# Three kinds of short products in a language-model tower become 128-row products

**Profiler page.** The page is one execution under the profiler, slowest core; times in us unless marked ns, Lnnn a source line. Parts: engine busy times, 40 slices in busy tenths (PEclk is TensorE's granted clock), DMA queues, the critical chain, the costliest instruction groups (busy, mean ns, idle before and its releaser), DMA issues.

```text
span 1657.9 us, 20001 instructions
## 1 busy us (share of the span) xinstructions
PE 1252.8 (76%) x7510; PEld 858.7 (52%) x7510; DVE 1054.9 (64%) x2119; ACT 559.0 (34%) x767; POOL 227.8 (14%) x308
## 2 busy tenths in 40 slices
PE   3655246559976898769975997599768986699678
PEld 2333124356645575636653764466455755466546
DVE  4678745685577756684677467856676576847423
ACT  3665321334224432423152314242334224232231
POOL 9000102110211020022001111102110201100000
PEclk8777557769997899779986998699879997799779
DMA  8996000000000000000000000000000000000000
GB/s 303 369 380 215 1 0 11 1 0 1 11 10 1 1 12 11 0 1 11 1 11 1 1 11 11 0 1 11 11 1 0 11 11 0 1 1 1 10 1 10
DMA packets 20573, 59.78 MB, mean 36 GB/s; under 512 B 4859, under 2 KB 13988, under 8 KB 16900
## 3 DMA queue, kind: packets, MB, share of 16 engines
q1 hardware_dynamic: 15892, 52.14, 8.7%
q0 software_dynamic: 4592, 6.46, 1.4%
HBM read 55.44 MB, written 3.15 MB: 35 GB/s over the span
## 4 chain that ended last, share of the span: by engine, by line
PE 56%; DVE 23%; issue 8%; DMA 6%; ACT 4%; SPq 1%; POOL 1%; DVEq 0%; ACTq 0%; PEldq 0%; POOLq 0%
PE ps L1047 20%; PE ps L1053 7%; DMA xh<-in_wcat 6%; PE ps L1242 5%; PE ps L1206 5%; PE ps L1132 3%; PE ps L1218 3%; PE ps L1190 3%; DVE ws L797 2%; PE ps L1093 2%; DVE stab L920 2%; PE ps L1055 1%; DVE xh L749 1%; ACT xh L481 1%; DVE big_b L820 1%
## 5 line engine op out<-in xcount | busy, mean ns | idle before, releaser
L1047 PE MATMUL ps<-xh,wcat 128*128 128x512 f16 x1560 | 380.1, 397 | 48.5 <-DVE xh L749 45.5
L1047 PEld LDWEIGHTS ps<-xh,wcat 128*128 128x128 f16 x1560 | 153.5, 101 | 238.6 <-DVE xh L749 51.9
L1093 PE MATMUL ps<-ident,norm 128*64 128x128 f32 (+1 forms) x384 | 69.4, 339 | 168.9 <-DVE norm L701 93.9
L392 POOL TENSOR_TENSOR rstd<-rstd,half 128x4 f32<-128x4 f32 x64 | 69.5, 1085 | 818.0 <-DVE rstd L697 815.1
L582 ACT ACTIVATE big_a<-ps 128x512 f32<-128x512 f32 x96 | 57.3, 597 | 340.8 <-PE ps L1047 340.7
L1053 PE MATMUL ps<-wcat,xh 128*128 128x384 f16 (+3 forms) x1120 | 151.1, 273 | 12.3 <-DVE xh L749 9.0
L1093 PEld LDWEIGHTS ps<-ident,norm 128*64 128x64 f32 (+1 forms) x384 | 51.8, 155 | 183.5 <-DVE norm L701 99.6
L1242 PE MATMUL ps<-down,big_b 128*128 128x192 f32 x768 | 134.9, 328 | 6.6 <-DVE big_b L1012 6.6
L1012 DVE TENSOR_TENSOR big_b<-ps,big_a 128x512 f32<-128x512 f32 x96 | 66.4, 692 | 105.2 <-PE ps L1047 99.1
L1242 PEld LDWEIGHTS ps<-down,big_b 128*128 128x128 f32 x768 | 125.2, 190 | 15.0 <-DVE big_b L1012 10.5
L480 ACT ACTIVATE ps<-ps,ln_cols 128x512 f32<-128x512 f32 (+1 forms) x48 | 35.6, 742 | 286.8 <-PE ps L1093 286.8
(11 more groups left out here) (227 smaller groups left out, 2080.2 us busy)
## 6 DMA issues: line engine op xcount, KB each, us to landing
big_a<-in_embeddings SPq DMA_DIRECT2D x14, 1344.0 KB, 14.3
big_b<-in_embeddings SPq DMA_DIRECT2D x14, 1344.0 KB, 14.1
norm<-in_wcat SPq DMA_DIRECT2D x7, 494.5 KB, 10.2
xh<-in_wcat SPq DMA_DIRECT2D x14, 247.2 KB, 12.7
out<-tok SPq DMA_DIRECT2D x8, 384.0 KB
big_a<-in_lora_a SPq DMA_DIRECT2D x14, 112.0 KB, 15.3
big_b<-in_lora_a SPq DMA_DIRECT2D x14, 112.0 KB, 15.3
down<-in_down POOLq DMA_DIRECT2D x1, 1152.0 KB, 19.4
```

What stands on the lines that cost most here:

```text
L392: nc.gpsimd.tensor_tensor(rstd[s][:, i_out, :], in0, half[:], ALU.pow).then_inc(*q)
L1047: last = nc.tensor.matmul(dst, w, xh[s][0:rows, plane, t0:t1], start=(n == 0), stop=(n == len(terms) - 1))
L1093: last = nc.tensor.transpose(bank[0:chans.stop - chans.start, src[part], t * P:(t + 1) * P], NX[s][:, t, chans], ident[:])
```

**Old kernel.**

- median of 3 runs: 1663.85 us (1662.52 to 1665.6)
- profiled execution: 1659.67 us, span 1657.9 us
- PE busy: 1252.8 us (76%) in 7510 matmul instructions
- DVE / ACT / POOL busy: 1054.9 (64%) / 559.0 (34%) / 227.8 us (14%)
- mean granted TensorE clock: 0.841 of full speed
- line 1218 (W2 products, behind the b2 bias): 71.0 us busy, x384
- chain that ended last, by engine: PE 56%, DVE 23%, issue 8%, DMA 6%, ACT 4%

**Task.**

```python
h = dora_embedding(x)                                    # table normalised by column norms
h = h + rwkv_block(layernorm(h))                         # ends in  x + (sr * y) @ Wo.T, then channel mix
scores = einsum("bsh,eh->bse", x, router_w) + router_b   # layer 0: 8 experts, top 2
...
h2 = gelu(h2 @ W1 + b1) @ W2 + b2                        # layer 1: attention, then this MLP
routing_probs = sigmoid(x @ router_w + routing_bias)     # layer 1: 3 experts, top 2, and a shared one
```

**Patch.** The Wo product of the second channel part uses all 128 rows: the weights get two planes, each with zeros in the rows of the other batch. The biases of both routers and b2 are held as fp16 rows, high and low part on two partitions of a 128-row tile that is zero elsewhere, and a 128 x 128 tile `pick` selects them. DVE prepares these tiles once, in the setup.

```diff
-        wo = sb("wo", [P, 2, C])
+        wo = sb("wo", [P, 3, C])
...
+        bias_w = sb("bias_w", [P, E0 + E1 + C], F16)
+        pick = sb("pick", [P, P], F16)
+        ROUTER0, ROUTER1, B2 = bias_w[:, 0:E0], bias_w[:, E0:E0 + E1], bias_w[:, E0 + E1:E0 + E1 + C]
...
-            (wo[C1:P, 1, :], a["WoT"][P:C, :]), (wu[C1:P, 1, :], a["wu"][P:C, :]),
+            (wo[C1:P, 2, :], a["WoT"][P:C, :]), (wu[C1:P, 1, :], a["wu"][P:C, :]),
...
-            for bias in (experts_b, router0_b[:], router1_b[:]):
+            for bias in (experts_b, router0_b[:], router1_b[:], b2):
                 nc.vector.tensor_scalar(bias, bias, WSCALE, None, ALU.mult).then_inc(proj_dve, 1)
+            nc.vector.memset(wo[C1:P, 1, :], 0.0).then_inc(proj_dve, 1)
+            nc.vector.memset(wo[0:C1, 2, :], 0.0).then_inc(proj_dve, 1)
+            nc.vector.memset(bias_w[:], 0.0).then_inc(proj_dve, 1)
+            nc.vector.memset(pick[:], 0.0).then_inc(proj_dve, 1)
+            dve.wait_ge(proj_dve, 12)
+            for row, w in ((0, 1.0), (32, 1.0), (64, 1.0 / WSCALE), (96, 1.0 / WSCALE)):
+                nc.vector.memset(pick[row:row + 1, :], w).then_inc(proj_dve, 1)
+            split = ((router0_b[:], ROUTER0, 0), (router1_b[:], ROUTER1, 0), (b2, B2, 64))
+            for bias, dst, row in split:
+                nc.vector.tensor_copy(dst[row:row + 1], bias).then_inc(proj_dve, 1)
+            dve.wait_ge(proj_dve, 19)
+            for bias, dst, row in split:
+                nc.vector.tensor_tensor(dst[row + 32:row + 33], bias, dst[row:row + 1], ALU.subtract).then_inc(proj_dve, 1)
...
-                    last = nc.tensor.matmul(dst, ones[0:1, :], bias, start=False, stop=True)
+                    last = nc.tensor.matmul(dst, pick[:], bias, start=False, stop=True)
...
-                        last = nc.tensor.matmul(bank_of(s, t), big_b[s][b * C1:(b + 1) * C1, CHUNK + h * P:CHUNK + (h + 1) * P],
-                                                wo[b * C1:(b + 1) * C1, 1, :], start=False, stop=True)
+                        last = nc.tensor.matmul(bank_of(s, t), big_b[s][:, CHUNK + h * P:CHUNK + (h + 1) * P], wo[:, 1 + b, :],
+                                                start=False, stop=True)
...
-                    nc.tensor.matmul(bank_of(s, k), ones[32:33, :], b2, start=True, stop=False)
+                    nc.tensor.matmul(bank_of(s, k), pick[:], B2, start=True, stop=False)
```

More of the change, by code:

```diff
@@ L99, in lm_tower @@
         proj1 = sb("proj1", [P, 2, (HEADS - HK0) * MF], F16)
-        wo = sb("wo", [P, 2, C])
+        wo = sb("wo", [P, 3, C])
         wvf = sb("wvf", [P, FT, C])
         router0_b = sb("router0_b", [1, E0])
-        bias_rows = sb("bias_rows", [33, C])
-        experts_b, b2 = bias_rows[0:E0, :], bias_rows[32:33, :]
+        bias_rows = sb("bias_rows", [65, C])
+        experts_b, b2 = bias_rows[0:E0, :], bias_rows[64:65, :]
+        bias_w = sb("bias_w", [P, E0 + E1 + C], F16)
+        pick = sb("pick", [P, P], F16)
+        ROUTER0, ROUTER1, B2 = bias_w[:, 0:E0], bias_w[:, E0:E0 + E1], bias_w[:, E0 + E1:E0 + E1 + C]
         b1 = sb("b1", [P, FT])
@@ L680, in _ @@
             dve.wait_ge(norm_dve, NORM_STEPS)
-            dve.wait_ge(proj_dve, 7)
+            dve.wait_ge(proj_dve, 22)
             def half_stats(s, b, x):
@@ L1138, in stage @@
                     for t in range(TILES):
-                        last = by_token(bank[:, 2, t * E0:(t + 1) * E0], halves("router0", 0, E0), s, t, router0_b[:])
+                        last = by_token(bank[:, 2, t * E0:(t + 1) * E0], halves("router0", 0, E0), s, t, ROUTER0)
                     last.then_inc(*moe_pe.step(s))
@@ L1224, in stage @@
                     for t in range(TILES):
-                        last = by_token(bank[:, 2, t * E1:(t + 1) * E1], halves("router1", 0, E1), s, t, router1_b[:])
+                        last = by_token(bank[:, 2, t * E1:(t + 1) * E1], halves("router1", 0, E1), s, t, ROUTER1)
                     last.then_inc(*rt_pe.step(s))
@@ L1277, in _ @@
             pe.wait_ge(const_dve, 5)
-            pe.wait_ge(proj_dve, 7)
+            pe.wait_ge(proj_dve, 22)
             pe.wait_ge(norm_dve, NORM_STEPS)
```

**After the run.** The kernel now needs 2.2% less time.

The changed kernel takes 1627.89 us (median of 4, 1623.43 to 1630.43) against 1663.18 us for the kernel before beside it: ratio 0.9776, 95% interval 0.9755 to 0.9798. It is 35 us faster, twice the forecast 18.

The account below looks back on a forecast made before the run. The prediction took the passes to be bound by TensorE's instruction stream; router biases 14, b2 9 and setup -2 gave 21 us at most, taken as 18, so 1646 us, between 1633 and 1657.

Parts of the forecast that it names:

- The router biases: At each route1 token tile, one fp16 product for the fp32 bias saves 0.27 us, 64 times: 17 us, 14 counted.
- b2: Before the W2 products, one fp16 product for the fp32 pair saves 0.43 us, 32 times: 14 us, 9 counted.
- The neighbours: The five fp16 router products at each bias: 0.21 us, used to price the new bias product at 0.04 us.
- Wo: Wo product pairs: 0.52 us with 64 rows and 0.52 us with 128, so nothing gained or lost.
- The sum: Whole kernel: 14 + 9 - 2 = 21 us gained at most, taken as 18.
- The share on the path: In the passes: 14 of 17 us and 9 of 14 us count; DVE's chains then keep a few us.
- The setup: Before the norm of the table: fourteen small DVE operations and two more waits add 2 us.
- The way to the other side: TensorE idles longer before DVE, clock falls a hundredth or two, products stretch about 25 us: about 1670 us; slower 0.06.

**Why the prediction had the direction right and the size wrong.**

**The main cause.** The changed kernel is 35 us faster mainly because TensorE no longer stops at each change between 128-row products and products on fewer rows. With the 64-row Wo products between 128-row ones, the loading of weights stood idle for 0.23 us at every change of rows in the stages shown; with all on 128 rows, loads run under products, beginning 0.33 us before the end of the one ahead. With only the biases made fp32 again, but on 128 rows, the kernel still took 1642.36 us against 1663.56: 21 of the 35 us come from the rows, and the other 14 from the biases' type, one fp16 instruction in place of an fp32 pair. With only the rows of the fp16 biases cut to 64, values, type and instruction count kept, a router tile (five products and a bias) went from 0.15 to 0.32 us. The six traces have 821 changes of rows, of fp32 and of fp16 products, between 128 rows and 1, 8, 12, 16, 64 or 81 and from 64 to 1. With loads and products matched by their order, the load behind a change never begins more than 0.07 us before the modelled end of the product ahead; where the rows stay the same, 6971 of the 7210 loads of the kernel before begin earlier than that. The stall strikes the untouched 128-row neighbour too: its load at 385.39 us, behind a 64-row product, comes after the same 0.23 us of idle weight loading.

**The router biases: a little small.** The prediction took 0.27 us off each of the 64 products, 17 us. Summed over the timeline, from the start of each run of products to the start of the next, idle time apart, they went from 21.8 to 1.8 us: 20.0 us. Part of that was the rows too: the fp32 pair takes 0.31 us on one row and 0.23 on 128. (The rows it read are of the layer-0 router with its eight columns, not of layer 1.)

**b2: right in size.** 14 us was forecast; it went from 16.6 to 2.8 us: 13.8. The reason given, the fp32 pair, was only part of it: an fp32 pair on 128 rows takes 0.33 us where the one-row pair took 0.52, so 0.19 of the 0.43 us a tile were the change of rows.

**The neighbours: left out.** The prediction took the pace of the five router products behind each bias, 0.21 us, as their own, and even priced the new product from it. It held a stall: after, they take 0.13 us. In the same sums all of them went from 13.4 to 8.2 us, 5.2 us, and the W2 products from 68.8 to 66.7, 2.1 more.

**Wo: the step that failed.** The prediction read 0.52 us for a 64-row pair and 0.52 us for a 128-row pair and concluded "nothing is gained or lost". Both figures held the stall of an alternating sequence. A 128-row pair among its like takes 0.33 us; that could have been read from the W2 products of the kernel before, twelve instructions in 2.15 us, stall at their end included, 0.36 us a pair:

```profile
389.03 2.22 PE L1218 MATMUL ps<-w,big_a 128*128 128x192 f32 x12
391.18 0.59 PE L1216 MATMUL ps<-bias_rows,ones 1*128 1x192 f32 x2
```

In the same sums Wo went from 36.4 to 24.3 us: 12.1 us where the prediction had none. Put back on 64 rows alone, its stage of four tiles took 4.17 us again, against 2.70; with the 64-row products in one group, so that rows change twice, it took 2.35.

**The sum.** TensorE gives 20.0 + 13.8 + 5.2 + 2.1 + 12.1 = 53 us, not the 31 (17 + 14) of the prediction. So the 21 us that it called the most became 35.

**The share on the path: right, in part by luck.** The prediction let 23 of its 31 us count, 74%, and then took off a few for DVE. The passes, from the first operation behind the setup to the end, are 38.8 us shorter, 73% of 53. But the share differs by part. Undone one at a time, Wo's rows cost TensorE 12.3 us and lengthened the passes by 12.7, the biases' rows 16.9 and 11.1, their type 21.6 and 12.7. Of the 14 us that didn't come through, about 5 went to other, unchanged products that took longer in sum, and the rest is idle time of TensorE. Waits in the passes, before (us in total, times, longest):

```profile
PE ps L1093 <- DVE norm L701: 93.9, 11, 10.5
PE ps L1093 <- DVE norm L726: 62.7, 8, 11.1
...
PE ps L1113 <- DVE big_b L823: 33.4, 3, 32.2
...
PE ps L1053 <- DVE xh L749: 9.0, 10, 2.7
```

And after:

```profile
PE ps L1109 <- DVE norm L717: 100.1, 18, 10.5
PE ps L1109 <- DVE norm L742: 66.4, 8, 14.5
...
PE ps L1129 <- DVE big_b L839: 35.1, 6, 32.2
...
PE ps L1069 <- DVE xh L765: 13.3, 10, 2.7
```

The four grew by 6.2, 3.7, 1.7 and 4.3 us. 3.4 of the second is the longest wait (11.1 to 14.5), which is the longer setup; the other 12.5 us are time that TensorE gained and then waited for DVE, and other waits shrank by some 2.

**The setup: right in kind, small.** 2 us was forecast for fourteen operations; there are fifteen, and 3.4 us was measured (14.42 against 11.02 us from the start of the column-norm reduction to the first operation of the passes), the same within 0.02 us in all five traces that contain it. 38.8 - 3.4 = 35.4 us, beside 35.3 by the medians; that they agree so closely is luck too, as the first stage alone differs by more between traces.

**The way to the other side did not come.** The prediction's way to a slower kernel was a TensorE that idles more, gets a lower clock and needs 25 us longer for its products. That TensorE has a lower clock where it is less busy stands in the page of before, in 40 slices of the span (busy share and granted clock in tenths):

```profile
PE   3655246559976898769975997599768986699678
PEclk 8777557769997899779986998699879997799779
```

All twelve slices with 9 have a clock of 9, the six with 5 have 6 or 7, those with 2 and 4 have 5 (the first, with 3, has 8). That it would fall by a hundredth or two here was the author's estimate. The mean granted clock of the profiled run was 0.833 where it had been 0.841, but other runs of the kernel before had 0.831 to 0.844. The 1560 large fp16 products, the same in both kernels, took 382.3 us in place of 380.1: 2 us, not 25.

**What to carry to other kernels.**

Before a short product is priced, look at the weight loads on either side of it: where they stand idle with nothing to wait for (0.23 us here) and the number of rows changes there, the cost is in the change and its neighbours pay it, so a product's own cost is read from a run of its like. Zero rows that bring a product to the same row count as its neighbours cost nothing here: fp32 instructions of 192 columns follow one another every 0.16 us on 64 rows as on 128. Where that isn't possible, products of one row count are better put together (the Wo stage took 2.35 us so, against 4.17 alternating, though the passes were 5.6 us longer than with zero rows). A bias that can be held as fp16 high and low rows is one instruction in place of two, which was worth 14 us here.

**What was not expected of the hardware.**

- The stall around fp32 products of 192 columns is the same in both directions and for 1 and for 64 rows: 0.22 to 0.23 us of idle weight loading at full clock. Elsewhere it was shorter: behind an fp16 bias of 192 columns on 64 rows the loading stood idle for 0.09 us, and around the router's products of eight and three columns for 0.02 us.
- With the 64-row Wo products in one group, its eight instructions of 192 columns took 0.86 us, against 1.49 us for the eight with 128 rows just ahead of them (383.85 to 385.34), a change of rows at the end of either. They start in pairs 13 to 14 ns apart, one on rows 0 to 63 with one on rows 64 to 127, and no stall shows between the two halves.
- The first stage, unchanged in all kernels, ended anywhere between 154.7 and 160.5 us (the start of the column-norm reduction) in six traces. Differences of a few us between single profiled spans mean little here. How much the length of the passes varies from run to run of one kernel is not shown, as each has one trace.
